# A graph attention layer whose edges are gathered in their own order, with one-hot matrices between nodes and edges

### What is the reference?

```python
# x [6250, 256], src and dst [206250], heads 8, 32 numbers a head
h = einsum('nf,fhd->nhd', layernorm(x), W)
a_src, a_dst = sum(h * att_src, -1), sum(h * att_dst, -1)
e = leaky_relu(a_src[src] + a_dst[dst], 0.2)
e_exp = exp(e - segment_max(e, dst)[dst])
alpha = e_exp / (segment_sum(e_exp, dst)[dst] + 1e-16)
x = x + relu(segment_sum(h[src] * alpha[:, :, None], dst) + bias)
# then y = layernorm(x): 16 experts (256 -> 512 -> 256), the best 2 of each row by a gate,
# x + layernorm(y + their weighted sum) * gamma + beta
```

### What does the change do?

The nodes stay in their own order, and a block of 128 nodes is a run of consecutive edges, cut in tiles of 128 edges, with an edge on each partition. A window is up to 36 tiles of one block; a block has as many windows as it needs (one, where it has at most 4608 edges), and the loops of all engines run over windows. POOL gathers the rows of a tile with one indirect DMA, 25 of them without a condition. For each window DVE makes one-hot matrices from edges to nodes in bf16, ACT widens them to f32 and makes the matrices from nodes to edges from `dst`, broadcast over the partitions (2.36 MB a window). The maximum over a node's edges comes from a scan along the edges, in three thirds of 12 tiles, each turned by PE before and after it; PE picks the value at each node's last edge, brings the node terms to the edges (36 matmuls of 16 columns), and sums the weighted rows by node (36 matmuls of 264 columns). `build_graph` no longer sorts, gathers neighbour lists or writes records; it finds the first edge of each block with one gather. The output is stored with plain DMAs.

```diff
+W = 36
+TH = 12
+NT = W // TH
 GS = 4
-W = 64
-GW = W // GS
...
+            pool.wait_ge(dst_padded, 32)
             pool.wait_ge(seg_found, 1)
-            for t in range(NB):
-                if t >= SRING:
-                    pool.wait_ge(seg_counted, t - SRING + 1)
-                nc.gpsimd.indirect_dma_start(seg_row[:, t % SRING, :], None, dst_pad[:, :],
-                                             bass.IndirectOffsetOnAxis(ap=seg_at[:, t:t + 1], axis=0)
-                                             ).then_inc(seg_gathered[t % SRING], 16)
-
-            pool.wait_ge(start_ready, 2)
-            for t in range(NB):
-                nc.gpsimd.indirect_dma_start(rec[:, t, C_NBR:C_NBR + W].bitcast(I32), None, src_pad[:, :],
-                                             bass.IndirectOffsetOnAxis(ap=start_i[:, t:t + 1], axis=0)
-                                             ).then_inc(nbr_fetched, 16)
-
-            pool.wait_ge(adst_ready, NB)
-            pool.wait_ge(nbr_fetched, 16 * NB)
-            for k in range(NB // B1):
-                pool.wait_ge(position_ready, k + 1)
-                for j in range(B1):
-                    t = k * B1 + j
-                    nc.gpsimd.indirect_dma_start(records[:, :], bass.IndirectOffsetOnAxis(ap=position_i[:, t:t + 1], axis=0),
-                                                 rec[:, t, :], None).then_inc(records_stored, 16)
-            pool.wait_ge(records_stored, 16 * NB)
+            nc.gpsimd.indirect_dma_start(seg_row[0:NE, :], None, dst_pad[:, :],
...
+            def gather(j, p, k, final):
+                slots = pool.value_load(plan[0:1, 1, bass.ds(j, 1)], min_val=LEAST_SLOTS + 1, max_val=W)
+                pool.wait_ge(idx_ready, j + 1)
...
-            def gather(b, p, k):
-                slots = slots_of(pool, b)
-                windows_before, slots_before = windows_before_of(pool, b), slots_before_of(pool, b)
-                windows = windows_for(pool, slots)
-                pool.wait_ge(rec_loaded[p], 16 * (k + 1))
-                nc.gpsimd.sem_inc(pool_filled, 1)
-                with nc.gpsimd.Fori(0, windows) as w:
-                    with nc.gpsimd.If(w > 0):
-
-                        pool.wait_ge(rows_gathered[p], (w * W + slots_before) * 16)
-                        next_nbrs(p, pool.snap((w + windows_before - k) & 4095, min_val=0, max_val=4095))
-
-                    pool.wait_ge(summed[p], w + windows_before + 1)
-                    nc.gpsimd.sem_inc(pool_filled, 1)
-                    rest = pool.snap(slots - w * W)
-
-                    def slot(s):
-                        nc.gpsimd.indirect_dma_start(rows[p][:, s, :], None, table[:, :],
-                                                     bass.IndirectOffsetOnAxis(ap=recb[:, p, C_NBR + s:C_NBR + s + 1].bitcast(I32), axis=0)
-                                                     ).then_inc(rows_gathered[p], 16)
-
-                    slot(0)
-                    for s in range(1, W):
-                        with nc.gpsimd.If(rest > s):
-                            slot(s)
-
-            alternating(nc.gpsimd, NB, gather)
+
+                def fetch(s):
+                    nc.gpsimd.indirect_dma_start(rows[p][:, s, :], None, table[:, :],
+                                                 bass.IndirectOffsetOnAxis(ap=idx[:, p, s:s + 1], axis=0)
+                                                 ).then_inc(rows_gathered[p][s // TH], 16)
+
+                for i in range(NT):
+                    if not (isinstance(j, int) and j < 2):
+                        pool.wait_ge(group_summed, NG * (j - 2) + (i + 1) * (TH // GS))
+                        nc.gpsimd.sem_inc(pool_filled, 1)
+                    for s in range(i * TH, (i + 1) * TH):
+                        if s <= LEAST_SLOTS:
+                            fetch(s)
+                        else:
+                            with nc.gpsimd.If(slots > s):
+                                fetch(s)
+
+            windows(nc.gpsimd, gather)
...
+            def edges_to_nodes(j, p):
+                after(dve, to_node_ready, NG * (j - 1))
+                after(dve, selected, NT * (j - 1))
+                dve.wait_ge(ends_turned, j + 1)
+                for i in range(NG):
+                    s = slice(i * GS, (i + 1) * GS)
+                    nc.vector.tensor_tensor(to_node_b[p][:, s, :], iota_n.unsqueeze(1).to_broadcast([P, GS, P]),
+                                            ps_prep[p][:, 1, s].unsqueeze(2).to_broadcast([P, GS, P]), ALU.is_equal
+                                            ).then_inc(to_node_b_ready, 1)
+            def third(j, p, k, i):
+                n = j * NT + i
+                own = Steps(dve, third_steps, n * THIRD_STEPS)
+                dve.wait_ge(wall_turned, n + 1)
+                own.do(nc.vector.tensor_copy(wall[:], ps_wall))
+                if i < NT - 1:
+                    dve.wait_ge(rows_gathered[p][i], 16 * TH * (k + 1))
+                else:
+                    dve.wait_ge(rows_gathered[p][i], dve.value_load(plan[0:1, 3, bass.ds(j, 1)], min_val=1, max_val=TH * MAXW) * 16)
+                after(dve, third_turned, n)
+                nc.vector.tensor_copy(a_src[:], rows[p][:, i * TH:(i + 1) * TH, D:TROW]).then_inc(a_src_ready, 1)
+                own.settle()
+                dve.wait_ge(third_turned, n + 1)
+                after(dve, so_far_turned, n)
+                nc.vector.tensor_tensor_scan(so_far[:], wall[:], ps_asrc, NEG, ALU.add, ALU.max).then_inc(scanned, 1)
+                dve.wait_ge(so_far_turned, n + 1)
+                dve.wait_ge(idx_ready, j + 1)
+                after(dve, selected, n)
+                s = slice(i * TH, (i + 1) * TH)
+                own.do(nc.vector.tensor_tensor(end_f[:], ps_so_far.rearrange("p (s h) -> p s h", h=H),
+                                               ends_at[:, p, s].unsqueeze(2).to_broadcast([P, TH, H]), ALU.mult))
+                nc.vector.tensor_copy(end_hi[:, :, H:H + 1], ends_at[:, p, s].unsqueeze(2)).then_inc(ends_ready, 1)
+                own.settle()
+                own.do(nc.vector.tensor_copy(end_hi[:, :, 0:H], end_f[:]))
+                own.settle()
+                nc.vector.tensor_tensor(end_lo[:, :, 0:H], end_f[:], end_hi[:, :, 0:H], ALU.subtract).then_inc(ends_ready, 1)
+            def tops(j, p, b):
+                own = Steps(dve, top_steps, j * TOP_STEPS)
+                a = adst[:, bass.ds(b, 1), :].rearrange("p o h -> p (o h)")
+                dve.wait_ge(selected, NT * (j + 1))
+                after(dve, expanded, j)
+                after(dve, probs_ready, 3 * j)
+                own.do(nc.vector.tensor_scalar(none[:], ps_sel[:, :, H], BIG, NEG, ALU.mult, ALU.add))
+                own.do(nc.vector.tensor_scalar(old[:], vals[:, H:2 * H], column(keep, j), column(fresh, j), ALU.mult, ALU.add))
+                own.do(nc.vector.tensor_copy(vals[:, 0:H], a))
+                own.settle()
+                own.do(nc.vector.tensor_tensor(logit[:], ps_sel[:, :, 0:H], none[:].unsqueeze(2).to_broadcast([P, W, H]), ALU.add))
+                own.settle()
+                own.do(nc.vector.tensor_reduce(peak[:], logit[:].rearrange("p s h -> p h s"), AX.X, ALU.max))
+                own.settle()
+                own.do(nc.vector.tensor_tensor(peak[:], peak[:], a, ALU.add))
+                own.settle()
+                own.do(nc.vector.scalar_tensor_tensor(out=peak[:], in0=peak[:], scalar=SLOPE, in1=peak[:], op0=ALU.mult, op1=ALU.max))
+                own.settle()
+                assert own.n == TOP_STEPS
+                nc.vector.tensor_tensor(vals[:, H:2 * H], peak[:], old[:], ALU.max).then_inc(vals_ready, 1)
+                dve.wait_ge(vals_ready, j + 1)
+                nc.vector.tensor_tensor(drop[:], old[:], vals[:, H:2 * H], ALU.subtract).then_inc(logits_ready, 1)
+            def logits(j, p):
+                own = Steps(dve, logit_steps, j * LOGIT_STEPS)
+                dve.wait_ge(expanded, j + 1)
+                l4 = logit[:].rearrange("p (a s) h -> p a s h", a=2)
+                own.do(nc.vector.tensor_tensor(l4, rows[p][:, :, D:TROW].rearrange("p (a s) h -> p a s h", a=2),
+                                               ps_exp[:, :, :, 0:H], ALU.add))
+                own.settle()
+                own.do(nc.vector.scalar_tensor_tensor(out=logit[:], in0=logit[:], scalar=SLOPE, in1=logit[:],
+                                                      op0=ALU.mult, op1=ALU.max))
+                own.settle()
+                own.do(nc.vector.tensor_tensor(l4, l4, ps_exp[:, :, :, H:2 * H], ALU.subtract))
+                own.settle()
+                nc.vector.tensor_scalar(logit[:], logit[:], MOST_LOGIT, None, ALU.min).then_inc(logits_ready, 1)
+            def products(j, p):
+                dve.wait_ge(probs_ready, 3 * (j + 1))
+                for i in range(NG):
+                    s = slice(i * GS, (i + 1) * GS)
+                    r = rows[p][:, s, 0:D].rearrange("p s (h d) -> p s h d", h=H)
```

(194 more changed lines are left out.)

1066 lines of the change are left out of this document (509 added, 557 removed).

### What did one profiled run look like?

The page is one execution under the profiler, slowest core; times in us unless marked ns, Lnnn a source line. Parts: engine busy times, 40 slices in busy tenths (PEclk is TensorE's granted clock), DMA queues, the critical chain, the costliest instruction groups (busy, mean ns, idle before and its releaser), DMA issues. The chain is left out here.

```text
span 3066.2 us, 39991 instructions
## 1 busy us (share of the span) xinstructions
PE 1519.4 (50%) x5619; PEld 926.8 (30%) x5620; DVE 1416.9 (46%) x3887; ACT 592.9 (19%) x1424; POOL 2016.9 (66%) x2081
## 2 busy tenths in 40 slices
PE   1760153535354354345444444445544428999970
PEld 1540021212122121122221112222212128998870
DVE  8730243545445355445555555555556420113625
ACT  0400000010110110111011111111111115666752
POOL 2776777777777777777777777777777744003716
PEclk9855576767676676677766677767776669999995
DMA  4613344444444444444444444444445475224724
GB/s 155 196 56 122 107 122 135 121 134 120 134 128 124 134 126 129 136 136 122 132 133 134 134 133 135 134 133 131 132 130 145 142 279 185 70 70 147 219 89 144
DMA packets 218173, 413.05 MB, mean 135 GB/s; under 512 B 43375, under 2 KB 135577, under 8 KB 217974
## 3 DMA queue, kind: packets, MB, share of 16 engines
q0 software_dynamic: 98640, 278.25, 32.1%
q1 hardware_dynamic: 90276, 102.66, 10.3%
q10 hardware_dynamic: 29216, 31.73, 2.9%
HBM read 318.36 MB, written 95.77 MB: 135 GB/s over the span
## 5 line engine op out<-in xcount | busy, mean ns | idle before, releaser
L810 POOL DMA_INDIRECT arena<-table,recb x1643 | 1596.3, 972 | 519.3 <-issue 512.6
L1050 PE MATMUL bank<-arena,ident 128*128 (+1 forms) x1712 | 860.8, 667 | 944.1 <-DVE arena L933 944.1
L1050 PEld LDWEIGHTS bank<-arena,ident 128*128 128x128 f32 x1712 | 364.6, 216 | 1405.2 <-DVE arena L933 949.6
L933 DVE TENSOR_TENSOR arena<-arena,bank x428 | 488.4, 1213 | 8.2 <-issue 8.2
L1330 POOL DMA_INDIRECT taken<-queue_out,slot x98 | 97.1, 991 | 312.7 <-DVEq L1447 220.2
L1538 PE MATMUL bank<-xT,w_now 128*128 128x128 f32 x1824 | 230.4, 281 | 17.8 <-ACT xT L1484 17.8
L902 DVE TENSOR_TENSOR logit<-arena,recb 128x512 f32<-128x512 f32 x49 | 33.9, 693 | 427.7 <-DMA arena<-table,recb 427.2
L1538 PEld LDWEIGHTS bank<-xT,w_now 128*128 128x128 f32 x1824 | 219.0, 197 | 19.8 <-ACT xT L1484 17.7
L1548 PE MATMUL bank<-arena,hT 128*128 x912 | 218.6, 383 | 4.3 <-DVE rows_out L1404 4.2
L1404 DVE TENSOR_TENSOR rows_out<-bank,b_b 128x256 f32<-128x256 f32 x114 | 48.4, 425 | 346.0 <-DMA queue_out<-rows_out 317.1
L1548 PEld LDWEIGHTS bank<-arena,hT 128*128 128x128 f32 x912 | 166.7, 193 | 23.2 <-issue 4.8
(11 more groups left out here) (233 smaller groups left out, 1865.4 us busy)
## 6 DMA issues: line engine op xcount, KB each, us to landing
arena<-table,recb POOLq DMA_INDIRECT x1643
queue_in<-zeros SPq DMA_DIRECT2D x49, 384.0 KB, 3.7
arena<-in_L_ffn_w_dram ACTq DMA_DIRECT2D x32, 512.0 KB, 11.2
rows_in<-queue_in SPq DMA_DIRECT2D x114, 128.0 KB, 2.1
queue_out<-rows_out ACTq DMA_DIRECT2D x114, 128.0 KB
queue_out<-zeros SPq DMA_DIRECT2D x49, 256.0 KB, 4.1
xy<-xy_out SPq DMA_DIRECT2D x49, 256.0 KB, 4.0
xy_in<-xy SPq DMA_DIRECT2D x49, 256.0 KB, 2.9
```

The source lines that it names most:

```text
L810: nc.gpsimd.indirect_dma_start(rows[p][:, s, :], None, table[:, :], bass.IndirectOffsetOnAxis(ap=recb[:, p, C_NBR + s:C_NBR + s + 1].bitca ...
L933: nc.vector.tensor_tensor(slots, slots, prob[:, bass.ds(i * GS, GS), :].unsqueeze(3).to_broadcast([P, GS, H, HD]), ALU.mult).then_inc(weig ...
L1050: last = nc.tensor.matmul(ps_sum[p][:, :].rearrange("p (s d) -> p s d", s=2), ident[:], rows[p][:, bass.ds(i * GS + c, 2), 0:D], start=(st ...
```

### What were the times without the change?

| what | value |
|---|---|
| time, median of 3 | 3059.91 us (3057.23 to 3063.2) |
| the profiled execution | 3068.0 us, span 3066.2 us |
| PE busy | 1519.4 us (50%) |
| DVE busy | 1416.9 us (46%) |
| ACT busy | 592.9 us (19%) |
| POOL busy | 2016.9 us (66%) |
| mean granted PE clock | 0.726 of full speed |
| DMA | 413.05 MB, mean 135 GB/s |

### Faster or slower?

Change in run time: +19.3%.

The kernel went from 3058.57 us (median, 3056.54 to 3063.2) to 3650.64 us (3646.02 to 3653.49): a ratio of 1.1932, 95% interval 1.1911 to 1.1952, so 19% slower. The forecast was 3400 us with a range up to 3640; the direction held, the time ended 11 us above the range.

The account below looks back on a forecast made before the run. POOL's row gathers were taken to bound the middle stage before (2116 us), and a chain of 54 us a window after, 530 more over 49 windows. 3060 + 530 - 170 - 20 = 3400 us; range 3070 to 3640.

Parts of the forecast that it names:

- the mechanism: Middle stage: POOL's gathers bound it before at 43.2 us a block; after, a DVE, PE and ACT chain of 54 us a window.
- the building of the graph and the end: Around the middle stage: graph building without neighbour gathers, ranking and record scatter, 170 us off; output stored directly, 20 off.
- the cheaper issue on POOL: POOL's gathers in the middle stage: 25 slots a window lose their condition, so POOL needs about 36 us; gain not cashed.
- the length of the window: Middle stage after the change: one chain over DVE, PE and ACT, 54 us a window, 49 of them 2646 us.
- the expansion: Node terms brought to edges on PE: 72 passes of 16 columns, 11.5 us a window, between 9 and 19.
- the sums: Sums by node on PE: 72 passes of 264 columns at up to 0.276 us, 17.5 us a window.
- the two thirds: Start of the window's chain: two thirds with their transposes, scans and selections, 10 us.
- the end: End of the window, with the square and the 1.28 us table load ahead of the root: 5 us.
- the maximum: Block maximum, ahead of the expansion in the window's chain: 2.5 us.
- the part between the expansion and the sums: Logits and exponentials, 2.5 us, then the next window's first third and its selections, 5 us.

### Why was the prediction right in direction and too low in time?

**The main cause.** Before, POOL's gathers paced the middle stage at 43.1 us a block, and a chain of work across DVE, PE and ACT of at most 36.6 us (an estimate from one block, in which DVE waited 6.5 of the 43.1 us for rows) was covered by them. The change made that chain 58.9 us, walked once a window; 49 windows are 2884 us where the blocks took 2112. The largest new link is the expansion of node terms to edges, 72 passes of f32 matmuls, 15.6 us; the scans of two thirds of the edges with their transposes and selections (10.6 us) and the block maximum (2.6) stand ahead of it. The weighted products and the sums by node behind it take 19.8 us, as they did before (20.0).

Two runs show that the chain is the limit and what the expansion costs. With a quarter of the gathers left out, the kernel took 3593 us in place of 3651, where POOL as the limit would have given about 3135; POOL worked 393 us less and waited 462 us longer. With the expansion alone in bf16 it took 3312 us, 339 of the 592 us that the change had cost. What the thirds and the maximum cost wasn't tested by a run; it is read from the timeline. With the sums by node in bf16 as well (their rows rounded) it took 3040 us, 0.9% under the kernel before as measured beside it. That last step saves on a part that the kernel before also had in f32, so it doesn't show where the 592 us went.

**Right: the mechanism.** The forecast had POOL's gathers as the limit before and one chain a window, hardly overlapping the next, as the limit after. That is what the traces show.

**Right: the building of the graph and the end.** Foreseen were 170 us off for the gathers of neighbour lists, ranking and records, and 20 off for the direct store of the output. The stages measured 168 and 20. The two rows of gathers that fell away stood for 201 us with their waits, and neither the 170 nor the 20 was worked out from rows, so that they came out this close is partly luck.

**Right: that the cheaper issue on POOL would buy nothing, and partly for a wrong reason.** The forecast gave POOL 36 us a window because 25 gathers lost their condition. The gap after a gather is 0.30 us with and without one; POOL still needs 41.8 us (33.4 gathers of 1.25). It made no difference, because the chain is longer.

**Wrong: the length of the window.** The sum had 54 us and the chip took 58.9, and 4.9 times 49 is 240 of the 251 us between the forecast of 3400 and the measured 3651. The mis-sized term is the expansion: 72 f32 passes of 16 columns were put at 11.5 us, a quarter of the way from a price at the higher clock (9) to one from the gate's passes (19), and took 15.6, 0.216 us each. That is 4.1 of the 4.9 us, about 200 us in all. They run entirely at a granted clock of 0.50, although PE shows no gap for 15.5 us, and no row of the trace of before showed such narrow f32 passes at the higher clock. Of the other terms, the sums (18.2 against 17.5), the two thirds (10.6 against 10), the end (5.7 against 5) and the maximum (2.6 against 2.5) were each short by a little, and the part between the expansion and the sums was put 1.4 us too long (6.1 measured, 7.5 foreseen). The range's upper end, 3640, is a window of 58.9 us and left no room beyond it.

The trace of before had the right price. The gate's four f32 passes of 16 columns run at a granted clock of 0.50 as well:

```profile
1539.07 1.03 PE L1027 MATMUL bank<-gate_sb,yT 128*128 128x16 f32 x4 [0.46 <-ACT yT L986]
```

Dividing their busy time by four gives the 0.26 us that the forecast had as its upper price, but a single one lasts 0.38 us from start to end and overlaps the next. The three steps from start to start are 1.03 less 0.38, 0.65 us together or 0.217 each (the gate's two matmuls are four passes), and 72 times that is 15.6 us, what the expansion took. With it the sum would have been 58 us a window and about 3600 us.

**What makes the expansion dear.** With the one-hot matrices and the node terms (in two parts) in bf16, the same 72 passes of 16 columns took 2.1 us, 0.028 each, at the same granted clock of 0.50. So the price is that of f32. A weight load, which runs beside the matmuls, lasts 333 ns in f32 and 104 in bf16. The Trainium skill, page "TensorE: Matmul & The Clock Gate", section "Weight-path perf modes — Fast Weight Load (FWL) and DoubleRow", says that the fast load of weights applies to 128 columns of weights of a type other than FP32. The 333 against 104 ns agree with that; how much of the step from 0.216 to 0.028 us a pass it explains isn't shown, since the moving operand changed its type too.

**Why taking it out gave only half.** The run with that one part in bf16 took 3312 us: 339 less, where 630 were expected. The passes lost 13.4 us a window and the window 7.0. DVE's own work for later windows had been done behind them and stands ahead of the logits in its program; it now ends 4.3 us after the last pass. DVE also stands for a while, waiting for nothing that the profile shows, each time its loop of two windows returns to its start, and that stall grew from 1.6 to 4.9 us, 1.5 us a window on average. Two small operations that split the node terms are the rest.

### What carries over to other kernels?

Before an engine's load is cut or moved, draw the window once as a chain, engine by engine, and compare its length with the limit of today: here the busy shares (PE 71%, POOL 54%, DVE 52% of the stage) show no limit at all, and the chain of 58.8 us shows it in a few rows. Price each link from start to start of back-to-back instructions; a short group's busy time divided by its count is too dear. A one-hot matrix is exact in bf16; keeping it in f32 cost a pass of 0.216 us here (16 moving columns) where a bf16 one cost 0.028, so split the other operand in a high and a low part instead. And when a term comes off a chain, look first at what was hidden behind it.

### What did the runs show that wasn't expected?

The place of a loop in an engine's program matters. DVE's loop covers two windows and returns to its start 22 times. Thirty one-element memsets ahead of it, nothing else changed, took the kernel from 3651 to 3716 us: at each return of the loop DVE stood 4.9 us in place of 1.6, and the instruction queue moved 140 packets in place of 29, five more for each return. The kernel with the bf16 expansion, which has two more DVE operations in each window, shows the same (140 packets, 4.9 us), and with the sums in bf16 as well it was 7.8 us; with the sums alone in bf16, which leaves DVE's program as long as it was, there were 28 packets and 1.6 us. The Trainium skill, page "Runtime: NRT & Kernel Launch", section "Instruction fetch mechanics", says that most engines keep 32 KiB of instructions in blocks of 16 KiB, 256 instructions each, and that a taken branch to a block that isn't among them waits for its transfer. The packets and the stall fit that: by such a rule the place where a loop begins can decide whether its return finds its first block still there. That this is the mechanism isn't shown beyond the packets. Why the stall is longer when both parts are in bf16 stays open, and so does the place that would avoid it there: moving that kernel's loop by 70 instructions left it at 7.6 us and the time rose from 3040 to 3105.

PE can show 15.5 us without a gap and stay at the lower clock: with f32 passes of 16 columns it was 0.50 throughout, and with the passes of 264 columns that followed it rose to 0.68 and then 1.00 within the next two stretches of 6 us.

A wait on a semaphore for a value that is read from memory stood beside about 1.1 us of idle time on DVE a window, ahead of the copy behind it (54.5 us in 48 times). In the run that waits for a value computed in the loop, and that also leaves out a quarter of the gathers, the row is gone and the kernel is 57 us faster.
